# Transformer block on eight cores: key tiles ahead of the first gate's dots, an earlier second normalisation and seventh maximum, and twelve first fillers

### What is the reference?

```python
mod = (_silu(L0_c) @ L0_wmod).reshape(L0_c.shape[0], 6, 1, -1)
sa, ca, ga, sb, cb, gb = (mod[:, 0], mod[:, 1], mod[:, 2], mod[:, 3], mod[:, 4], mod[:, 5])
ga = (2 * (ga >= 0) - 1) * jnp.maximum(jnp.abs(ga), 0.25)   # gb likewise
...
h = _layernorm(x, axis=-1) * (1 + ca) + sa
x = x + ga * attn(h)
h = _layernorm(x, axis=-1) * (1 + cb) + sb
x = x + gb * ffn(h)
...
# attn: a convolution of 3 taps gives q, k, v (128 wide), then
qh = einsum('btd,dhe->bthe', q, wq) + bq                    # kh, vh likewise
scores = where(causal, einsum('bqhe,bkhe->bhqk', qh * scale, kh), NEG_INF)
o = einsum('bhqk,bkhe->bqhe', softmax(scores), vh)
o = einsum('bqhe,hed->bqd', o, wo) + bo
return o @ proj_w + proj_b
# ffn: y = x @ (weight * scales by groups of 128).T, rounded to float16
```

### What was edited?

Four orders and one count differ. On GpSimd, the normalisation of w = 1 stands ahead of the two scale products. On VectorE, the key tiles of j = 2 and j = 4 stand among the scalings of the feed-forward weights, ahead of all four dots of the first gate; one dot of the gate is ahead of the first maxima, the other three stand around the reciprocal of w = 0, and the gate's own steps follow them. The maximum of w = 6 stands ahead of the probability columns of w = 3. TensorE begins with 12 matmuls on zeros, and not 10.

```diff
--- before.py
+++ after.py
@@ -459,9 +459,9 @@
             for d in range(DT):
                 ffn_weights(d)
             normalise(0)
+            normalise(1)
             scale_product(2)
             scale_product(3)
-            normalise(1)
             gate_projection()
             fold_scales()
             fold_columns()
@@ -872,19 +872,21 @@
             for m in range(3):
                 conv_out(m)
             keys(0)
-            for d in range(DT):
-                scale_ffn(d)
+            scale_ffn(0)
+            scale_ffn(1)
+            keys(2)
+            scale_ffn(2)
+            scale_ffn(3)
+            keys(4)
             late_dot(GATE1, 0)
-            keys(2)
-            late_dot(GATE1, 1)
-            late_dot(GATE1, 2)
-            keys(4)
-            late_dot(GATE1, 3)
             maxima(0)
             maxima(1)
             keys(5)
+            late_dot(GATE1, 1)
+            inverses(0)
+            late_dot(GATE1, 2)
+            late_dot(GATE1, 3)
             gate(GATE1, 0)
-            inverses(0)
             late_dot(SHIFT2, 0)
             late_dot(SHIFT2, 1)
             late_dot(SHIFT2, 2)
@@ -906,8 +908,8 @@
             prob_columns(2)
             inverses(4)
             late_dot(GATE2, 0)
+            maxima(6)
             prob_columns(3)
-            maxima(6)
             inverses(5)
             maxima(7)
             prob_columns(4)
@@ -946,7 +948,7 @@
                     nc.tensor.matmul(b[:, :], zeros[:, 0:P], zeros[:, :], start=True, stop=True)
 
             pe.wait_ge(zeros_done, 1)
-            keep_clock(10, bank[FILL_BANK])
+            keep_clock(12, bank[FILL_BANK])
             pe.wait_ge(ones_done, 1)
             pe.wait_ge(scale_row_in, 16)
             for d in range(DT):
```

### Where does the old version spend its time?

How to read it: one execution, slowest core, us unless ns; L and a number is a source line. 1 busy time by engine, 2 the same in 40 slices (tenths; PEclk the granted TensorE clock), 3 DMA queues, 4 the chain that set the end, 5 groups by cost and what they waited for, 6 DMA issues and landing times.

```text
span 70.5 us, 1445 instructions; the slowest of 8 cores (69.5 to 70.5 us)
## 1 busy us (share of the span) xinstructions
PE 63.1 (90%) x432; PEld 47.5 (67%) x435; DVE 51.9 (74%) x153; ACT 42.1 (60%) x144; POOL 33.8 (48%) x74
## 2 busy tenths in 40 slices
PE   3991599999999999998999999999999999999900
PEld 1320186889998999876646867767788599769600
DVE  3078305699999944999999699776969887298570
ACT  0763380557299223770699998998497855363420
POOL 5865900200348800057035979658868896414000
PEclk9999965899999999999999999999999999999999
DMA  0885999999999979999989998200000000000142
GB/s 0 280 86 176 328 309 304 320 346 323 282 351 358 360 291 344 330 325 349 323 244 301 101 216 307 88 0 0 0 0 9 0 0 0 0 0 5 51 166 81
DMA packets 3757, 12.96 MB, mean 184 GB/s; under 512 B 547, under 2 KB 803, under 8 KB 3238
## 3 DMA queue, kind: packets, MB, share of 16 engines
q1 hardware_dynamic: 3456, 12.72, 58.8%
q10 hardware_dynamic: 294, 0.16, 0.9%
HBM read 12.35 MB, written 0.52 MB: 183 GB/s over the span
## 4 chain that ended last, share of the span: by engine, by line
PE 80%; DMA 8%; ACT 3%; DVE 2%; ACTq 1%; issue 1%
PE bank L987 15%; DMA scale_row<-ffn_s 8%; PE bank L1056 8%; PE bank L958 7%; PE bank L1089 6%; PE bank L1120 6%; PE bank L1133 6%; PE bank L1102 5%; PE bank L1070 5%; PE bank L1178 3%; PE bank L939 3%; PE bank L1171 3%; PE bank L1144 2%; PE bank L946 2%; PE bank L1084 2%; PE bank L1186 2%
## 5 line engine op out<-in xcount | busy, mean ns | idle before, releaser
L568 ACT ACTIVATE mod_area<-bank,neg_max 128x128 f32<-128x128 f32 x32 | 11.4, 393 | 1.4 <-DVE neg_max L813 1.4
L437 POOL TENSOR_TENSOR mod_area<-mod_area,row_inv 128x512 f32<-128x512 f32 x7 | 7.3, 1040 | 6.2 <-DVE row_inv L817 6.2
L987 PE MATMUL bank<-k_area,cw 128*128 128x128 f32 x72 | 10.0, 275 | 0.0
L987 PEld LDWEIGHTS bank<-k_area,cw 128*128 128x128 f32 x72 | 9.3, 192 | 0.6
L697 DVE SCALAR_TENSOR_TENSOR late_w<-late_w,bank 128x512 f32<-128x512 f32 x14 | 9.2, 676 | 0.0
L697 DVE SCALAR_TENSOR_TENSOR mod_area<-mod_area,bank 128x512 f32<-128x512 f32 x8 | 5.4, 682 | 3.3 <-PE bank L939 3.3
L946 PE MATMUL bank<-zeros 128*128 128x512 bf16 x17 | 6.6, 526 | 1.2 <-DVE zeros L710 1.2
L1056 PE MATMUL bank<-c,w_qkv 128*128 128x256 f32 x32 | 7.7, 382 | 0.0
L568 ACT ACTIVATION_READ_ACCUMULATOR mod_area<-bank,neg_max 128x1 f32 x32 | 7.4, 232 | 0.0
L1056 PEld LDWEIGHTS bank<-c,w_qkv 128*128 128x128 f32 x32 | 5.9, 190 | 1.8 <-issue 1.0
L352 POOL TENSOR_TENSOR u_sum<-cw 128x256 f32<-128x256 f32 x3 | 2.4, 811 | 6.7 <-DMA cw<-conv_w 6.7
(11 more groups left out here) (145 smaller groups left out, 142.6 us busy)
## 6 DMA issues: line engine op xcount, KB each, us to landing
late_w<-mod_late SPq DMA_DIRECT2D x4, 1024.0 KB, 23.6
mod_area<-mod SPq DMA_DIRECT2D x4, 512.0 KB, 11.2
w_qkv<-wqkv SPq DMA_DIRECT2D x3, 512.0 KB, 15.4
cw<-conv_w SPq DMA_DIRECT2D x2, 576.0 KB, 9.9
cw<-conv_w SPq DMA_DIRECT2D x3, 384.0 KB, 13.2
xr<-x SPq DMA_DIRECT2D x2, 256.0 KB, 3.4
w<-ffn_w SPq DMA_DIRECT2D x1, 512.0 KB, 16.4
wo_w<-wo SPq DMA_DIRECT2D x1, 512.0 KB, 23.4
```

Source lines behind the costliest of these rows:

```text
L437: nc.gpsimd.tensor_tensor(p, p, row_inv[:, w, :].unsqueeze(2).to_broadcast((P, HB, P)), ALU.mult).then_inc(norm_done, 1)
L568: ins = nc.scalar.activation(prob[:, w // 2 % 2, (w % 2) * HB + k, :], heads_of(s_bank(w))[:, k, :], ACT.Exp, bias=neg_max[:, w, k:k + 1], ...
L987: return nc.tensor.matmul(conv_part(m, i), weights, ht[:, d, i, :], start=d == 0 and i == DIRECT0, stop=d == DT - 1, skip_group_check=True)
```

### What were the times without the change?

| what | value |
|---|---|
| median of the runs | 72.62 us (72.2 and 73.03) |
| the profiled execution, its own time | 72.29 us |
| its span on the slowest core, core 6 | 70.5 us (cores 69.5 to 70.5) |
| busy: PE, DVE, ACT, POOL | 63.1, 51.9, 42.1, 33.8 us |
| mean granted TensorE clock, core 6 and core 3 | 0.976 and 1.000 |
| spans of core 6 and core 3 | 70.5 and 70.3 us |

### What did the forecast say?

The prediction took TensorE to bound the kernel from 32.0 us on, where the change acts. It summed 72.6 us + 2.7 of delay - 0.2 of clock gain = 75.1 us, range 73.9 to 76.6.

### Faster or slower?

Slower: a run takes 2.8% more time than it did.

| | before | changed |
|---|---|---|
| median | 73.05 us (10 runs) | 75.61 us (11 runs) |
| ratio | 1 | 1.028, 95% interval 1.021 to 1.036 |
| profiled execution, its own time | 72.29 us | 75.75 us |
| span of its slowest core | 70.5 us | 73.9 us |
| span of the median core of the two dies | 70.2 and 70.1 us | 72.1 and 71.9 us |

What follows compares the result with a forecast made beforehand.

Steps and rivals of the forecast that it cites:

- the products are held up: GpSimd's two scale products, behind the second normalisation: predicted to end near 45.5 us, where they had ended at 40.59.
- the late exponentials: ScalarE's third exponentials, behind part sums and fold columns: start near 46.7 us instead of 42.89, TensorE's third transpose about 3 late.
- the reciprocal's delay: VectorE's new order: some 1.6 us lost, 0.64 regained, so the second normalisation's reciprocal ends near 41.9 us, not 40.75.
- what the seventh maximum gives back: VectorE's seventh maximum, made sooner: gives back ScalarE's idle 1.17 us ahead of 50.25 us.
- Its 2.7 us: The delay left downstream, after the seventh maximum's return, added to the time of the kernel before.
- The 0.6 us that TensorE was said to have to spare: Slack ahead of TensorE's third transpose: 0.6 us, so that it comes about 3 us late and not 3.8.
- the half-speed stretch near 10 us: TensorE's clock dip near the start: may go with two more fillers, saving 0.2 us or so.
- The rival in which the products are not held up in earnest: GpSimd's scale products not delayed; clock dip and half of a 0.70 us TensorE wait go: 71.4 us, no chance of its own.

### Why was the prediction right, and where its terms were off?

The prediction was 75.1 us, slower by over 2%; measured were 75.61 us and a ratio of 1.028 (1.021 to 1.036).

- **The main cause is the move of the second normalisation ahead of the two scale products on GpSimd.** That move alone, in the kernel before, gave a ratio of 1.029 (1.019 to 1.039); all of the change without it gave 1.0005 (0.9945 to 1.0065).
- **Right: the products are held up, and all that needs them comes late.** On core 5 GpSimd waits for a reciprocal that ends at 40.3 us, normalises in 1.04 us, and the products end at 43.85 instead of 40.5. ScalarE's part sums wait 3.52 and 0.51 us for them. The exponentials behind them start at 44.0 to 45.5 us over the eight cores instead of 41.6 to 42.9, and TensorE's third transposes come 2.1 us late, after waits of 1.41 us (fold rows) and 0.63 us (third normalisation). The Trainium skill's "Trainium Architecture — The Big Picture", section Inside one NeuronCore, says that each engine has its own instruction stream and meets the others only through semaphores. The trace agrees: GpSimd is idle for 4.88 us up to 40.35 although the weights of its products had landed before that (VectorE used those of the same transfer from 39.50), since its own list puts another step first.
- **Off: which path carries the loss.** The prediction took the late exponentials as the path to the third transposes and said of the fold rows only that they wait too. It is the other way round. In the changed kernel with the exponentials moved ahead of the part sums, so that they start at 42.3 us, the third transposes came only 0.63 us sooner on core 5 (0.8 us in the middle of the cores, counted from the first query tile): the wait for the third normalisation was gone, but the one ahead of the fold rows was still 1.40 us. These rows need fold columns that GpSimd finishes at 45.96, because behind the late products its list has the gate's product of 1.27 us and the fold steps.
- **Mis-sized: the reciprocal's delay.** The step said that VectorE's new order would make it later by a microsecond, near 41.9 us, and so the exponentials 3.8 us late, at 46.7. VectorE did lose that time: from the first scores to the reciprocal it is 10.19 us on core 5 instead of 8.94, and TensorE waited 1.01 us for the eighth key tile. But the first scores started 1.2 us sooner (30.1 us against 31.3 in the middle of the cores), and the reciprocal came at 40.2 us as before. About 0.5 us of this is the earlier first query tile (25.6 against 26.1), the rest the new order of the key tiles. The prediction was read on core 6 alone, where the third key tile doesn't wait for a DMA; on core 0 of the kernel before it stands behind a dot that waits 1.00 us for its weights, and TensorE waits 1.29 us for the tile. That gain was missed. (The step also speaks of the second gate; what the change moves there is the first gate's.)
- **Mis-sized: what the seventh maximum gives back.** The step took 1.17 us, ScalarE's idle time ahead of the seventh exponentials. That idle time did vanish (50.53, 50.87 without a gap on core 5). But TensorE was the limit there: from the third transposes to the first high product of the feed-forward part it took 13.13 to 13.14 us on the six cores without a fall of the clock, against 13.41 to 13.42 on all eight before. Over all kernels measured it is 13.07 to 13.14 us with the maximum moved and 13.40 to 13.48 without, again on the cores whose clock didn't fall. The give-back was 0.3 us.
- **The sum came out near by errors that cancelled, which is luck.** Its 2.7 us are the exponentials' delay of 3.8 less the 1.17. The 0.6 us that TensorE was said to have to spare were left out: with them its own terms give 2.0. Measured were 2.6 us of delay at the exponentials, 2.1 at the third transposes, and 0.3 given back. The net of 2.5 us in the sum is near the 2.0 us that a ratio of 1.028 makes of 73 us. The median of 75.61 us also holds what the sum didn't have: falls of TensorE's clock near 48 us (with the two waits filled by matmuls on zeros the median was 74.54 us), and a kernel before that measured 73.05 us and not 72.62.
- **Wrong: the evidence on the clock at the start.** The prediction took core 3 of the kernel before as one that kept full clock, from its mean of 1.000, and put the worth of the half-speed stretch near 10 us at 0.2 us. The durations say otherwise. The two fences are the same four transposes on core 3 and core 5 of the kernel before:

```profile
9.24 1.06 PE L939 MATMUL bank<-ident,silu 128*128 128x128 f32 x4
```

```profile
8.26 0.60 PE L939 MATMUL bank<-ident,silu 128*128 128x128 f32 x4
```

  Core 3 took 1.06 us, core 5 0.60, and core 3 started its convolution at 15.1 us, core 5 at 12.6. Core 3 ran at half speed to about 14.7 us while its granted clock reads 1.00. With ten matmuls on zeros at the start, 5 of 24 cores began it at 15.1 us or later, four of them at half speed from the start, core 3 among them; with twelve, none of 40 began it after 14.3. The stretch that the prediction read on core 6 is another thing, a fall recorded as 0.50 in 10 to 12 us, behind a DMA wait of 2.22 us. It did not go with the change: core 4 of the changed kernel shows 0.50 in 8 to 10 us, behind such a wait of 1.32 us.
- The key tiles' order on VectorE is a loss of 1.1% by itself (interval 0.2% to 1.9%) and costs nothing in the whole without GpSimd's move. The twelve matmuls at the start are a likely reason, but the two were not run together without the rest, and the seventh maximum's 0.3 us is also in that sum.
- The rival in which the products are not held up in earnest is ruled out by the rows: ScalarE waits 4.0 us for them.

### What carries over to other kernels?

Before a step is moved ahead on an in-order engine, ask what it waits for and what the engine did in that time: the step itself gains nothing from standing in front of its own input (at most the time for which it stood behind the displaced work, 0.88 us on one core here), and all that it displaces comes later, with every engine that needs it. Here 2.5 us of products had filled the gap at no cost. Follow the delay through the engine's own list too: 1.41 of the 2.04 us for which TensorE newly waits ahead of the third transposes came from steps that merely stand behind the products in GpSimd's list. When cores differ, read the waits on several of them: one core's trace hides both a gain (a DMA wait that this core doesn't have) and a limit (the slowest core sets the time).

### What did the hardware show that was not expected?

- The granted clock can read 1.00 in a stretch where TensorE runs at half speed. Core 3 of the kernel before: four 128 x 128 transposes in 1.06 us at a recorded 1.00, against 0.60 us on core 5. "TensorE: Matmul & The Clock Gate" in the Trainium skill (section Wait — 56ns, not 53.3ns?) has 426.7 ns for a matmul of 512 columns at 1.2 GHz and 215.7 ns at 2.4 GHz; the ten first matmuls on zeros, of 512 columns each, took 4.45 us on core 6, some 0.44 us each, which is near the former, in a stretch recorded as full clock.
- TensorE's clock fell to half, 1.2 GHz, on two of the changed kernel's eight cores, from about 48.2 and 48.5 us, after waits of only 1.41 and 0.63 us around 1.1 us of work, and the same waits left the other six at full speed. It cost those cores 1.5 us. The kernel before with GpSimd's two steps exchanged had the same waits, and there too two of eight cores fell. With eight matmuls on zeros in the waits, all eight stayed at full speed in the profiled execution, and so did all eight where only the wait of 1.40 us was left.
- Two more matmuls at the start changed how often TensorE stays at half speed. The four matmuls right behind the first ones on zeros took 1.86 to 1.88 us on 9 of 24 cores with ten, and 1.02 to 1.38 us on all 40 cores with twelve.
